# A table by destination node, made inside the edge network's stage instead of in a stage of its own

## The chip, the cores and the metric

The kernel runs on one core of one Trainium2 chip. The metric is the device time of one execution in microseconds (us), given as the median of three runs. The engines are TensorE (PE, with its weight loads PEld), VectorE (DVE), ScalarE (ACT), GpSimd (POOL) and SyncE (SP). SP and ACT issue ordinary DMA transfers; POOL issues the indirect ones, which gather or scatter rows by a list of indices.

## The reference

Four graph layers, each with a residual and a layer norm, on 100,000 nodes of 64 features and 50,000 edges, which are sorted by destination. Only the first matters here:

```python
seg_sum = segment_sum(edge_attr, src, N)          # 50,000 x 32 into 100,000 nodes
seg_max = segment_max(edge_attr, src, N)
cnt = segment_sum(ones, src, N)
h = concatenate([seg_sum, where(cnt > 0, seg_max, 0), seg_sum / maximum(cnt, 1), u[0]])
x = layernorm(x + relu(h @ W1 + b1) @ W2 + b2)
```

The second layer needs, for each node, a normalizing factor from the weights of the edges that end in it. That factor and the position of the node's last edge in the order by destination are the two columns of the table `nd`, one row for each of the 100,000 nodes. The first layer norm's stage reads `nd` and puts it into the rows of `x1`.

## The kernel before, in words

The kernel is a list of stages with a barrier of all engines between them (`build`). Each stage is a block in which every engine has its own program, ordered by semaphores. In order: setup, two radix passes, the tables and totals of order D (edges by destination), `node_table_phase`, `sort_phase` (edges by source, order S), the totals of S, `edge_mlp_phase`, `first_norm_phase`, `message_phase` p1, `conv_phase`, `root_norm_phase`, `message_phase` p3, `norm_message_phase`, `two_norms_phase`.

Edges are padded to EP = 50,176 = NB * TB * P: NB = 98 blocks of TB = 4 tiles of P = 128 edges.

`node_table_phase` (line 877) makes `nd` almost wholly on DVE. PE turns the tables `put` and `root` to 98 rows of 512; DVE ranks the last edges of the nodes in each row, packs them to the left by nine `spread`s (line 1030: five DVE instructions each, on 512 columns), and cuts each row into pieces whose lengths are powers of two. POOL scatters the ten sets of pieces into `packed` in memory (line 976), so that all nodes with edges lie in one list, then gathers for each of 125 partitions the stretch of the list that can hold its 800 nodes (`deg_got`, line 981; where it starts comes from `deg_row_of`, line 969). Ten more `spread`s, on 800 columns, bring each entry to its node, and `copy_predicated` puts them into `fill_nd`, which SP stores. Every instruction of a `spread` waits for the one before. SP fills the table `m0` with its default row meanwhile (`fill_table`), after it has stored a pad of -1 into `packed`.

`sort_phase` (line 1122) is a bitonic sort on DVE. SP fills the table `m1` meanwhile.

`edge_mlp_phase` (line 1380) goes over the 98 blocks, each engine in order:

- POOL gathers the four tiles of block b into one of four buffers (`mlp_got`, line 1420). Before it does, PE must have turned block b - 4 and ACT have kept two columns of it.
- SP loads, for block b, a row of flags and one of inverse counts, each broadcast to 32 partitions, into one of two buffers. It waits for `cat_ready` of block b - 2.
- PE turns the gathered attributes (line 1444), multiplies block b - 1 by W1 (line 1452) and block b - 2 by W2 (line 1461).
- DVE makes the cut row from the flags (line 1516), scans for sums (1517) and for maxima (1519), copies the maxima into `cat` (1521), multiplies sums by inverse counts (1522), and adds b2 for block b - 2 (1530).
- ACT keeps two columns, applies the relu to block b - 1, marks two columns of the result and issues its store.

`message_phase` gathers 392 tiles as well; p3 has an argument `fill`, by which ACT issues a fill of 256 KB a block (`fill_rows`) behind its store, and p1 has none.

`quads` writes an engine's program with a loop over most blocks, `straight` without a loop; `(lag, stage)` means that the stage is done for block k - lag in iteration k.

## Time and profile before

| | |
|---|---|
| three runs | 4928.44, 4933.44, 4936.19 us; median 4933.44 |
| the profiled execution | 4910.64 us, its span 4908.6 us |
| busy | POOL 3203.2 us, DVE 2937.9, PE 2464.1, ACT 811.4 |
| node table's stage | 115.9 to 281.5 us |
| sort | 281.5 to 465.4, totals of S to 483.8 |
| edge network's stage | 484 to 1025 us |
| message stage p1 | 1574 to 2098 us |

Times within the profile are counted from the span's start. The profiled execution is one execution, and its own time lies beside its span; the runs are others. A row of a group of instructions gives the busy time, the mean of one, and the time in which the engine sat idle just before them, with what ended it ("issue" is time in which it waited for nothing that the profile shows). The name of a tile is that of the program, with the buffer's number left out: both `m0` and `m1` are shown as `m`.

### The profile page before, as it was taken

How to read it: one execution, taken by the hardware profiler on the slowest of the kernel's cores; microseconds unless marked ns; L12 is line 12 of the kernel's file. 1: busy time of each engine (PE TensorE's matmuls, PEld its weight loads, DVE VectorE, ACT ScalarE, POOL GpSimd, SP SyncE). 2: the span in 40 equal slices, each digit the busy share in tenths (PEclk: the TensorE clock that was granted, in tenths of full speed). 3: DMA queues.
4: the chain of work that ended last, by engine and by line, in shares of the span. 5: the costliest groups of instructions: out<-in, count | busy, mean ns of one | idle time of the engine just before them, and what ended most of it. 6: DMA issues, size and time to landing. Idle time of an engine off the chain costs nothing. (4 is left out here: it accounts for less than half of the span.)

```text
span 4908.6 us, 49157 instructions
## 1 busy us (share of the span) xinstructions
PE 2464.1 (50%) x8374; PEld 1609.1 (33%) x8374; DVE 2937.9 (60%) x5221; ACT 811.4 (17%) x2019; POOL 3203.2 (65%) x3173
## 2 busy tenths in 40 slices
PE   1001787855554333355565665655555455545554
PEld 0000555522221121133443444434444344332222
DVE  3787888844444444455555888964443566546666
ACT  1000222211111000012222333320000111102222
POOL 0100777767776777766775777737776777757775
PEclk9999998567776555578777777765555555557777
DMA  4673333346665444478887888847776798978887
GB/s 135 234 298 134 58 63 63 63 112 198 206 199 163 102 101 101 103 120 136 138 140 156 272 278 267 258 135 175 174 178 167 130 149 144 135 187 281 283 286 247
DMA packets 960104, 830.20 MB, mean 169 GB/s; under 512 B 607590, under 2 KB 773456, under 8 KB 959241
## 3 DMA queue, kind: packets, MB, share of 16 engines
q10 hardware_dynamic: 532202, 469.58, 30.7%
q0 software_dynamic: 101504, 110.91, 18.1%
q1 hardware_dynamic: 326300, 248.68, 17.7%
q14 instruction: 71, 0.58, 0.0%
q8 instruction: 27, 0.44, 0.0%
HBM read 445.70 MB, written 399.08 MB: 172 GB/s over the span
## 5 line engine op out<-in xcount | busy, mean ns | idle before, releaser
L1584 POOL DMA_INDIRECT p_got<-x,p_get x784 | 789.0, 1006 | 333.9 <-issue 216.7
L1420 POOL DMA_INDIRECT mlp_got<-e_rows,from_i x392 | 404.7, 1032 | 321.4 <-POOLq L165 202.3
L1772 POOL DMA_INDIRECT conv_pair<-sums,conv_get x392 | 392.3, 1001 | 169.2 <-issue 112.4
L1971 POOL DMA_INDIRECT m<-t_staged,S_put_i_table x392 | 401.3, 1024 | 151.8 <-issue 106.6
L1638 PE MATMUL p_turned<-ident,p_msg 128*64 128x128 f32 x784 | 203.5, 415 | 584.2 <-DVE p_msg L1677 582.5
L1971 POOL DMA_INDIRECT m<-l_staged,D_put_i_table x392 | 398.0, 1015 | 150.0 <-issue 111.8
L1971 POOL DMA_INDIRECT m<-l_staged,S_put_i_table x392 | 401.0, 1023 | 140.6 <-issue 111.2
L2396 POOL DMA_INDIRECT n_got<-sums,n_get x392 | 397.5, 1014 | 140.9 <-issue 116.4
L2077 PE MATMUL l_root_ps<-root,l_xt 128*128 128x256 f32 (+1 forms) x846 | 299.3, 521 | 215.3 <-DVE l_pre L2098 215.3
L2077 PEld LDWEIGHTS l_root_ps<-root,l_xt 128*128 128x128 f32 (+1 forms) x846 | 217.6, 272 | 300.6 <-issue 257.4
L1638 PEld LDWEIGHTS p_turned<-ident,p_msg 128*64 128x64 f32 x784 | 105.3, 159 | 631.3 <-issue 491.5
L2590 PE MATMUL t_both<-t_x,ident 128*128 128x512 f32 (+1 forms) x242 | 167.1, 786 | 259.6 <-DMA t_m<-m 239.1
L2256 PE MATMUL l_both<-l_x,ident 128*128 128x512 f32 (+1 forms) x242 | 161.4, 760 | 264.2 <-DMA l_m<-m 236.2
L2464 PE MATMUL n_res<-l3w,n_tot 64*128 64x64 f32 x784 | 190.0, 421 | 206.0 <-DVE n_tot L2514 206.0
L2464 PEld LDWEIGHTS n_res<-l3w,n_tot 64*128 64x128 f32 x784 | 174.2, 325 | 247.5 <-issue 213.6
L1688 DVE TENSOR_TENSOR_SCAN p_tot<-p_flags,p_tot,p_turned 64x512 f32<-64x512 f32 x196 | 248.2, 1266 | 0.0
L1609 ACT ACTIVATE p_feats<-p_got 128x256 f32<-128x256 f32 x196 | 81.6, 416 | 965.1 <-DMA p_got<-x,p_get 965.1
L2267 DVE TENSOR_REDUCE l_stat<-l_both 128x13 f32<-128x832 f32 (+1 forms) x61 | 61.9, 1015 | 274.4 <-PE l_both L2256 274.3
L1907 DVE SCALAR_TENSOR_TENSOR conv_stage<-conv_res,D_root_table,root_b 128x128 f32<-128x128 f32 x392 | 109.8, 343 | 189.9 <-DMA conv_rows<-conv_stage 183.3
L1461 PEld LDWEIGHTS mlp_res<-w,mlp_hid 128*128 128x128 f32 x784 | 187.7, 329 | 98.9 <-issue 98.9
L1668 DVE TENSOR_SCALAR S_end_root_table<-p_got 128x4 f32 (+1 forms) x98 | 18.5, 189 | 309.1 <-DMA p_got<-x,p_get 309.1
L1843 PE MATMUL conv_pt<-ident,conv_pair 128*128 128x128 f32 x392 | 83.1, 349 | 230.2 <-DVE conv_pair L1877 230.2
(412 smaller groups left out, 5970.2 us busy)
## 6 DMA issues: line engine op xcount, KB each, us to landing
m<-fill SPq DMA_DIRECT2D x60, 832.0 KB
l_m<-m ACTq DMA_DIRECT2D x60, 832.0 KB
m<-fill ACTq DMA_DIRECT2D x195, 256.0 KB
t_m<-m ACTq DMA_DIRECT2D x60, 832.0 KB
x<-l_row ACTq DMA_DIRECT2D x60, 442.0 KB, 4.6
l_x<-x ACTq DMA_DIRECT2D x60, 442.0 KB
m<-fill_m SPq DMA_DIRECT2D x60, 429.0 KB
l_m<-m ACTq DMA_DIRECT2D x60, 429.0 KB
```

What stands on the lines that cost most here:

```text
L1420: nc.gpsimd.indirect_dma_start(got[:, q, i, :], None, rows[:, :], bass.IndirectOffsetOnAxis(ap=from_i[:, at:at + 1], axis=0), bounds_check ...
L1461: ins = nc.tensor.matmul(res[:, s, i * D:(i + 1) * D], hid[:, s, i * P:(i + 1) * P], g.w2[:, :], start=True, stop=True)
L1584: nc.gpsimd.indirect_dma_start(got[:, q, i, :], None, table[:, :], bass.IndirectOffsetOnAxis(ap=get[:, at:at + 1], axis=0), bounds_check=l ...
L1638: ins = nc.tensor.transpose(turned[:, s, i * P:(i + 1) * P], msg[:, s, i, :], g.ident[:, :])
L1688: nc.vector.tensor_tensor_scan(tot[:, s, :], flags[:, s, :], turned[:, s, :], tot[:, 1 - s, TB * P - 1:TB * P], ALU.mult, ALU.add).then_in ...
L1772: nc.gpsimd.indirect_dma_start(pair[:, q, i, 0:D], None, table[:, :], bass.IndirectOffsetOnAxis(ap=get[:, at:at + 1], axis=0), bounds_chec ...
L1971: nc.gpsimd.indirect_dma_start(table[:, :], bass.IndirectOffsetOnAxis(ap=o.put_i[:, at:at + 1], axis=0), staged[:, s, i, :], None, bounds_ ...
L2077: ins = nc.tensor.matmul(root_ps[0:p, i * 2 * D:(i + m) * 2 * D], xt[0:m * D, s % 2, i // 2 * p:(i // 2 + 1) * p], g.root1[0:m * D, 0:m * ...
L2256: ins = nc.tensor.matmul(both[0:p, s, a * D:e * D], g.ident[0:p, 0:p], part[0:p, s, a:e, 0:D], start=start, stop=not start)
L2396: nc.gpsimd.indirect_dma_start(got[:, q, i, :], None, sums[:, :], bass.IndirectOffsetOnAxis(ap=get[:, at:at + 1], axis=0), bounds_check=li ...
L2464: ins = nc.tensor.matmul(res[:, s, i * D:(i + 1) * D], tot[:, s, i * P:(i + 1) * P], weight[:, :], start=True, stop=True)
L2590: ins = nc.tensor.matmul(both[0:p, s, a * D:e * D], g.ident[0:p, 0:p], part[0:p, s, a:e, 0:D], start=start, stop=not start)
```

## The change

`node_table_phase` is gone. Its DVE program is cut into steps with a rough price each (the `yield`s below, in nanoseconds), and `edge_mlp_phase` does some of them after each block's own work: the steps on edges in the first blocks until they are done (`NODE_STEP` = 1550 a block), the steps on nodes from block 58. PE's two small steps come in its iterations 5 and 8, POOL's row gather before block 12, its ten scatters before blocks 42 to 51, its big gather before block 55. PE and DVE have no loop in this stage any more.

In the same stage DVE no longer makes the cut row: the totals' stage makes all of them and stores them, and SP loads a third row a block. DVE no longer copies the maxima: ACT does, and PE waits for both. The scan for maxima comes first.

The fills move: `m0` is filled in the sort's stage, and `m1` in the edge stage and in p1, by ACT, a block at a time. The pad's memset, the iotas and the pad's store go to the sort's stage.

```diff
@@ totals_phase
+                    sp.wait_ge(cuts_ready, 1)
+                    sp.dma_start(o.cuts.rearrange("(r n) -> r n", r=NB), cuts[:, :]).then_inc(stored, 16)
+                    sp.wait_ge(stored, 32)
...
+                    nc.vector.tensor_scalar(cuts[:, :], flags[:, :], 1.0, HUGE, ALU.subtract, ALU.mult).then_inc(cuts_ready, 1)
@@ edge_mlp_phase, POOL
+ROW_AT, PIECES_AT, GOT_AT = 12, 42, 55
+NODE_STEP = 1550
...
+                def node_step(blk):
+                    if blk == ROW_AT:
+                        pool.wait_ge(t.put_stored, 16)
+                        pool.wait_ge(t.row_at_ready, 1)
+                        nc.gpsimd.indirect_dma_start(
+                            t.row_of[:, :], None, t.put_rows[:, :], bass.IndirectOffsetOnAxis(ap=t.row_at[:, 0:1], axis=0),
+                            bounds_check=rows_limit, oob_is_err=False).then_inc(t.row_in, 16)
+                    elif 0 <= blk - PIECES_AT < levels:
+                        k = blk - PIECES_AT
+                        level = levels - 1 - k
+                        a, n = starts[level], 1 << level
+                        pool.wait_ge(t.piece_ready, max(k, 1))
+                        nc.gpsimd.indirect_dma_start(
+                            g.packed[:, :], bass.IndirectOffsetOnAxis(ap=t.where[:, level:level + 1], axis=0),
+                            t.unique[:, a:a + n, :].rearrange("p n f -> p (n f)"), None).then_inc(t.piece_sent, 16)
+                    elif blk == GOT_AT:
+                        pool.wait_ge(t.piece_sent, 16 * levels)
+                        pool.wait_ge(t.at_ready, 1)
+                        nc.gpsimd.indirect_dma_start(
+                            t.got[:, :, :].rearrange("p n f -> p (n f)"), None, g.packed[0:own + EP, :],
+                            bass.IndirectOffsetOnAxis(ap=t.at[:, 0:1], axis=0), bounds_check=packed_limit, oob_is_err=False
+                        ).then_inc(t.got_in, 16)
@@ edge_mlp_phase, SP
+                    load_row(sp, o.cuts, cut, rows_in, blk, s)
...
+                sp.wait_ge(t.put_ready, 1)
+                sp.dma_start(t.put_rows, t.put[:, :]).then_inc(t.put_stored, 16)
+                quads(sp, (0, load))
+                sp.wait_ge(t.put_stored, 16)
+                sp.wait_ge(t.table_ready, 1)
+                sp.dma_start(table.rearrange("(p n) c -> p n c", p=ND_P), g.fill_nd[:, :, :]).then_inc(t.stored, 16)
@@ edge_mlp_phase, PE
+                    pe.wait_ge(cat_ready, blk + 1)
+                    pe.wait_ge(most_kept, blk + 1)
...
-                quads(pe, (0, turn_attr), (1, first_product), (2, second_product))
+                straight((0, turn_attr), (1, first_product), (2, second_product), (2, node_step))
@@ edge_mlp_phase, ACT
+                def keep_most(blk, q, turn):
+                    s = q % 2
+                    act.wait_ge(most_ready, blk + 1)
+                    nc.scalar.activation(cat[A:2 * A, s, :], most[:, s, :], ACT.Copy).then_inc(most_kept, 1)
...
-                quads(act, (0, keep), (1, relu), (2, mark), (3, store))
+                quads(act, (0, keep), (0, keep_most), (1, relu), (2, mark), (3, store), (3, fill_part))
+                act.wait_ge(filled, 16 * NB)
@@ edge_mlp_phase, DVE
+                def spread(count, size, bit, fields, per):
+                    ch.link(nc.vector.tensor_scalar(go, here, bit, 1, ALU.logical_shift_right, ALU.bitwise_and))
+                    yield size + 200
+                    ch.link(nc.vector.tensor_scalar(there, here, (1 << (valid_bit + 1)) - 1 - s, None, ALU.bitwise_and))
+                    yield size * 3 // 4
...
+                def node_step(blk, q, turn):
+                    if blk == 4:
+                        find_rows()
+                    elif blk == 8:
+                        find_places()
+                    elif blk == ROW_AT + 3:
+                        count_row()
+                    if blk < GOT_AT:
+                        while spent["edges"] < (blk + 1) * NODE_STEP:
+                            spent["edges"] += next(edge_part, BIG)
+                        assert blk < PIECES_AT or spent["edges"] >= BIG
+                    elif blk >= GOT_AT + 3:
+                        while spent["nodes"] < (blk - GOT_AT - 2) * NODE_STEP or blk == NB - 1 and spent["nodes"] < BIG:
+                            spent["nodes"] += next(node_part, BIG)
...
-                    ch.link(nc.vector.tensor_scalar(cut[:, :], flags[:, s, :], 1.0, HUGE, ALU.subtract, ALU.mult))
...
-                    nc.vector.tensor_copy(cat[A:2 * A, s, :], most[:, s, :])
...
-                quads(dve, (0, scans), (2, finish))
+                straight((0, scans), (2, finish), (0, node_step))
@@ sort_phase
+                nc.gpsimd.memset(g.node_pad[:, :], -1.0).then_inc(padded, 1)
                 nc.gpsimd.iota(edge_i[:, :], [[1, wide]], base=0, channel_multiplier=wide).then_inc(counted, 1)
@@ build
-        node_table_phase(b, g, order_d, nd, fill=(m0, g.fill_m[:, :, :]))
-        b.clear()
-        sort_phase(b, g, order_s, g.from_i, fill=(m1, g.fill_1[:, :, :]))
+        sort_phase(b, g, order_s, g.from_i, fill=(m0, g.fill_m[:, :, :]))
...
-        edge_mlp_phase(b, g, order_s, e_rows, g.from_i, mlp_rows)
+        edge_mlp_phase(b, g, order_s, e_rows, g.from_i, mlp_rows, (m1, g.fill_1, 0), order_d, nd)
...
+        message_phase(b, g, order_d, "p1", x1, R1, D, None, sums1, saved=x1_edges,
+                      fill=(m1, g.fill_1, NB))
```

## Rows read from the trace of the kernel before

**Rows 1.** Timeline of the node table's stage: start us, length us, engine.

```profile
115.86 0.56 POOL L959 IOTA deg_col_i<- 98x512 int32 x1 [111.92 <-ACTq L956]
...
272.77 0.28 SPq L998 DMA_DIRECT2D nd<-fill_nd  x1
...
281.49 0.55 POOL L1190 IOTA sort_edge_i<- 98x512 int32 x1 [88.74 <-POOLq L165]
```

**Rows 2.** Busy us (instructions) of PE, PEld, DVE, ACT, POOL by stretch; clock, DMA share, GB/s.

```profile
116.00:200.00 84.00, 3.95 (x18) 2.91 (x18) 57.04 (x125) 0.00 (x0) 15.47 (x18) 1.00 0.92 337
200.00:281.00 81.00, 0.00 (x0) 0.00 (x0) 60.61 (x58) 0.00 (x0) 0.00 (x0) 1.00 0.07 30
281.00:360.00 79.00, 7.77 (x28) 4.96 (x28) 67.57 (x185) 0.00 (x0) 0.77 (x3) 1.00 1.00 409
484.00:1025.00 541.00, 422.60 (x1372) 281.48 (x1372) 430.70 (x590) 116.23 (x490) 404.71 (x392) 0.82 0.35 61
3261.00:3795.00 534.00, 291.60 (x1176) 226.76 (x1176) 214.65 (x497) 41.08 (x99) 395.22 (x392) 0.50 0.69 171
```

**Rows 3.** Groups of the edge network's stage: busy us, mean ns, idle before, releaser.

```profile
L1420 POOL DMA_INDIRECT mlp_got<-e_rows,from_i x392 | 404.7, 1032 | 321.4 <-POOLq L165 202.3 <-issue 113.9 <-ACT S_w_table L1472 4.6
...
L1517 DVE TENSOR_TENSOR_SCAN mlp_cat<-mlp_flags,mlp_cat,mlp_turned 32x512 f32<-32x512 f32 x98 | 124.2, 1268 | 3.5
L1519 DVE TENSOR_TENSOR_SCAN mlp_most<-mlp_cut,mlp_most,mlp_turned 32x512 f32<-32x512 f32 x98 | 121.8, 1242 | 0.0
...
L1522 DVE TENSOR_TENSOR mlp_cat<-mlp_cat,mlp_inverse 32x512 f32<-32x512 f32 x98 | 66.9, 682 | 1.3
...
L1521 DVE COPY mlp_cat<-mlp_most 32x512 f32<-32x512 f32 x98 | 41.9, 427 | 3.3
L1516 DVE TENSOR_SCALAR mlp_cut<-mlp_flags 32x512 f32<-32x512 f32 x98 | 41.8, 426 | 90.9 <-PE mlp_turned L1444 90.8
L1530 DVE TENSOR_TENSOR mlp_stage<-mlp_res,b 128x256 f32<-128x256 f32 x98 | 41.6, 425 | 7.6 <-PE mlp_res L1461 4.6
```

**Rows 4.** Gathers of the edge stage, p1 and p3: ns, first and last start.

```profile
L1420 POOL DMA_INDIRECT mlp_got<-e_rows,from_i x392: 992/997/1535, 484.5 to 1007.4; - x196
...
L1584 POOL DMA_INDIRECT p_got<-x,p_get x392: 992/997/1251, 1574.2 to 2086.3; - x196
...
L1584 POOL DMA_INDIRECT p_got<-x,p_get x392: 992/997/1253, 3267.9 to 3781.3; - x196
```

**Rows 5.** POOL's group of stage p1.

```profile
L1584 POOL DMA_INDIRECT p_got<-x,p_get x392 | 393.8, 1005 | 143.5 <-issue 107.1 <-DVE p_get L1660 24.3 <-ACT p_feats L1609 12.2
```

**Rows 6.** Node table's stage: POOL's transfers, what waited for got, two DVE groups.

```profile
L969 POOL DMA_INDIRECT deg_row_of<-deg_put_rows,deg_row_at x1: 1568/1568/1568, 125.1 to 125.1; - x1
...
L976 POOL DMA_INDIRECT deg_packed<-deg_unique,deg_where x10: 952/956/1437, 172.0 to 183.9; - x10
...
L981 POOL DMA_INDIRECT deg_got<-deg_packed,deg_at x1: 1283/1283/1283, 191.5 to 191.5; - x1
...
210.10 0.58 DVE L1107 CAST deg_node<-deg_node_i 125x800 f32<-125x800 int32 x1 [32.32 <-DMA deg_got<-deg_packed,deg_at]
...
L1031 DVE TENSOR_SCALAR deg_moved<-deg_shift 125x800 int32<-125x800 int32 (+1 forms) x19 | 9.6, 506 | 0.6
...
L1038 DVE MEMSET deg_pad<- 118x1296 f32 x1 | 1.1, 1138 | 1.3 <-PEq L165 1.3
```

**Rows 7.** Timeline: a gather that starts during a cut.

```profile
518.52 0.40 DVE L1516 TENSOR_SCALAR mlp_cut<-mlp_flags 32x512 f32<-32x512 f32 x1
...
518.63 1.17 POOL L1420 DMA_INDIRECT mlp_got<-e_rows,from_i  x1 [0.30 <-issue]
```

**Rows 8.** First instructions of the stages behind the edge stage, p1 and p3.

```profile
1025.43 0.40 ACTq L2303 DMA_DIRECT2D l_x<-in_x_dram  x1
...
2098.08 0.36 SPq L1780 DMA_DIRECT2D conv_flag_rows<-D_flags_dram  x1
...
3796.04 0.93 SPq L2408 DMA_DIRECT2D n_feats<-x_edges  x2
```

More of the change, by code:

```diff
@@ new lines, with edge_mlp_phase @@
+ROW_AT, PIECES_AT, GOT_AT = 12, 42, 55
+NODE_STEP = 1550
+def edge_mlp_phase(b, g, o, rows, from_i, out, fill, od, table):
+    nc = b.nc
+    with ExitStack() as c:
+        got = b.sb("mlp_got", [P, 4, TB, EROW], F32, c)
+        flags = b.sb("mlp_flags", [A, 2, TB * P], F32, c)
+        inverse = b.sb("mlp_inverse", [A, 2, TB * P], F32, c)
+        cut = b.sb("mlp_cut", [A, 2, TB * P], F32, c)
+        most = b.sb("mlp_most", [A, 2, TB * P], F32, c)
+        cat = b.sb("mlp_cat", [3 * A, 2, TB * P], F32, c)
+        hid = b.sb("mlp_hid", [P, 2, TB * P], F32, c)
+        stage = b.sb("mlp_stage", [P, 2, TB, M0], F32, c)
+        turned = b.ps("mlp_turned", [A, 2, TB * P], F32, c)
+        hidden = b.ps("mlp_hidden", [P, 2, 512], F32, c)
+        res = b.ps("mlp_res", [P, 2, 512], F32, c)
+        small = b.ps("deg_moves", [P, 1024], F32, c)
+        t = NodeTable(b, g, od, c, small[:, :].bitcast(I32))
+        wide, own, levels, valid_bit, starts = t.wide, t.own, t.levels, t.valid_bit, t.starts
+        rows_ps = [small[0:1, 800 + k * NB:800 + k * NB + NB] for k in range(2)]
+        all_ps = [small[0:ND_P, 800 + k * NB:800 + k * NB + NB] for k in range(2)]
+        base_ps = small[0:NB, 800 + 2 * NB:801 + 2 * NB]
+        rows_in = [b.sem(f"mlp_rows_in{s}", c) for s in range(2)]
+        got_in = [b.sem(f"mlp_got_in{q}", c) for q in range(4)]
+        turned_ready = b.sem("mlp_turned_ready", c)
+        kept_ready = b.sem("mlp_kept_ready", c)
+        chain = b.sem("mlp_chain", c)
+        cat_ready = b.sem("mlp_cat_ready", c)
+        hidden_ready = b.sem("mlp_hidden_ready", c)
+        hid_ready = b.sem("mlp_hid_ready", c)
+        res_ready = b.sem("mlp_res_ready", c)
+        stage_ready = b.sem("mlp_stage_ready", c)
+        marked_ready = b.sem("mlp_marked_ready", c)
+        most_ready = b.sem("mlp_most_ready", c)
+        most_kept = b.sem("mlp_most_kept", c)
+        zeroed = b.sem("mlp_zeroed", c)
+        filled = b.sem("mlp_filled", c)
+        sent = [b.sem(f"mlp_sent{s}", c) for s in range(2)]
@@ L964, in _ @@
[L964 removed]
+                limit = pool.to_reg(EP - 1)
                 rows_limit = pool.to_reg(NB - 1)
                 packed_limit = pool.to_reg(own + EP - 1)
[L967 to L971 removed]
@@ L1011, in _ @@
[L1011 to L1018 removed]
+                    ins.then_inc(t.turned, 1)
@@ L1020, in _ @@
             @block.vector
             def _(dve):
-                ch = Chain(dve, chain, 0)
+                end = slice(TB * P - 1, TB * P)
+                ch = Chain(dve, t.chain, 0)
                 ch.step(0)
+                kept, moves, unique, base = t.kept, t.moves, t.unique, t.base
+                nc.vector.memset(cat[0:A, 1, :], 0.0).then_inc(zeroed, 1)
+                nc.vector.memset(most[:, 1, :], 0.0).then_inc(zeroed, 1)
+                dve.wait_ge(t.turned, 2)
+                nc.vector.tensor_copy(t.put[:, :], hidden[0:NB, 0, :]).then_inc(t.put_ready, 1)
```

669 lines of the change are left out of this document (326 added, 343 removed).

## The prediction

> **What bounds the kernel now.** I read the views in this order: where the stage of the node table begins and ends, the busy times by stretch, the groups of instructions of the edge network's stage, and the gathers' first and last starts in the three stages that look alike.
>
> The node table's stage is a stage of its own: its first instruction starts at 115.86 us, its last transfer is issued at 272.77, and the next stage (the sort) starts at 281.49 with the same kind of instruction [rows 1]. Nothing of another stage runs beside it except the fill of m0. DVE is busy 57.0 us in its first half and 60.6 in its second [rows 2], 117.7 together, of 165.6 us. POOL issues 12 indirect transfers there. So the stage is a chain on DVE with two gaps, and a fill that shares the DMA engines.
>
> The edge network's stage (484 to 1025) is bound by POOL. Its 392 gathers are busy 404.7 us, and the 391 steps from the first start, 484.5, to the last, 1007.4, take 522.9, or 5.35 us for the four of a block [rows 3, 4]. DVE works 4.46 us a block there (0.43 + 1.27 + 1.24 + 0.43 + 0.68 + 0.43) and sits idle 90.9 us ahead of the cut, waiting for PE [rows 3]. So DVE has some 0.9 us a block to give without a change of anything, and the change needs more than that.
>
> The gathers of message stage p1 have the same form, and take 1005 ns in the mean where those of the edge stage take 1032 [rows 3, 5]. p1 issues its 392 in 512.1 us, 5.24 a block; p3, which has a fill of 256 KB a block on ACT's queue as the edge stage and p1 will have, takes 513.4 [rows 4].
>
> **The change part by part.** *The removed stage.* From 115.86 to 281.49: -165.6 us. All of it goes, the barrier at its end too, since the sort reads nothing of the node table and its own start stands where this stage's stood.
>
> *Sort.* It gets the fill of m0 in place of that of m1: 60 transfers of 429 KB for 60 of 832. With the larger fill the DMA engines were at a share of 1.00 from 281 to 360, and DVE was still busy 67.6 of 79 us [rows 2], so I give the smaller one nothing. If that cover failed, the fill would have to outlast a DVE chain that ends 176 us after the stage's start; it is half as long as one that did not. The memset of the pad now stands on POOL ahead of the three iotas for which DVE waits. DVE took 1.14 us for it [rows 6]; POOL's own time is not in the trace. Bounds 0 (DVE has two memsets of its own first) and 2.3 (twice DVE's); I take 1.2, near the row.
>
> *Totals.* One tensor_scalar of 98x512 on DVE; the tensor_scalar of 32x512 takes 0.43 [rows 3]. The store of it goes out behind that of the inverse while DVE goes on to the roots: +0.5.
>
> *Edge stage, POOL.* It is the bound, so everything in its queue counts. Added: row_of 1.57, ten pieces 10.1 (1.44 and nine of 0.96), got 1.28, and 0.3 of issue behind each of the 12: 16.6 us [rows 6]. Taken away: what DVE's cut and copy did to the gathers. A gather that starts at 518.63, 0.1 us after a cut began, takes 1.17 us and not 1.00 [rows 7]. Against p1 the stage loses 522.9 - 512.1 = 10.8 us this way over 196 such DVE instructions, 0.055 each. The node steps bring some 35 of this kind (19 masks of L1031, the copies and casts from and to SBUF): +2. The fill: p3 less p1, +1.3 [rows 4]. POOL's last gather then starts 16.6 - 10.8 + 2 + 1.3 = +9.1 us later, counted from the stage's start.
>
> The Trainium skill ("SBUF — State Buffer", section "SBUF: two separate sides") says of this that a DVE copy in a two-port mode locks GpSimd out of the port with which it writes descriptors, for the whole instruction. The trace agrees in kind. Of the 83.7 us of cut and copy only 10.8 reached the gathers [rows 3, 4], so the lock costs what of it a gather's start falls into, and not the whole duration.
>
> *Edge stage, waits in POOL's queue.* row_of, at block 12, waits for DVE's block 8, ten pieces from block 42 on for a DVE list that is written to be done by then, got at block 55 for the last piece, issued 4 blocks (21 us) before. Behind each wait stand the gathers. Where it stands now, got was issued 7.6 us after the last piece [rows 6], so 21 are enough. POOL comes to block 12 three blocks after its gathers of block 8, some 14 us after their data landed; DVE, late by what find_rows costs (below), would finish block 8 about then: 0 to 3 us, I take 1. got reads 1.2 MB; its issue started at 191.5 and DVE could begin on it at 210.1 [rows 6]. Gathers behind it may land late by these 18.6 us. POOL may be three blocks (15.7 us) ahead of PE, which covers most: 0 to 10, counting what DVE then lacks in time, I take 1.
>
> *Edge stage, DVE.* It loses cut and copy (0.86 a block) and keeps 3.62; with the gaps that is 3.65. Its node steps: 117.7 less the pad memset is 116.5 us of instructions, 121 with gaps of 0.03. By the written budget (1550 units a block, and the lengths of the steps), 58 us of them fall in blocks 0 to 34 and 63 in blocks 58 to 96, 1.66 and 1.61 a block. So DVE needs 5.31 and 5.26 us a block there, against POOL's 5.24 to 5.28: even, within what the rows can tell. DVE also loses some 5 us once, at block 4, where find_rows waits for PE's product that PE issues only in its iteration 5. Blocks 35 to 57 have no node steps (slack of 1.6 each), so what DVE has lost by then is made up; only what it falls behind in the last 39 blocks is left at the end, about 3 us (39 x 0.02, one step of up to 3 us in block 96, and the late got).
>
> *Edge stage, the others.* ACT gets a copy of 32x512 and the fill's issue; it was busy 116 of 541 us, PE 423 [rows 2]. PE waits for ACT's copy as well as for DVE's product. The maximum's scan is now first, so the copy (0.4 to 0.7 us) runs beside the second scan and the product (1.27 + 0.68): hidden. If it were not, 0.7 would delay PE, and PE has 1 us a block. SP issues three rows a block and not two, and at the start it stores the turned table before the first rows; POOL needs nothing of DVE before block 4, so a late start of 3 us is hidden.
>
> *Edge stage, its end.* From the last gather's start to the next stage it takes 18.0 us [rows 4, 8]. Added: the fills' landing, for which p3's end is 14.8 and p1's 11.8 after their last gather [rows 4, 8]: +3; DVE's backlog +3; less 0.8 for cut and copy. The store of the node table (8.7 us from issue to the next stage [rows 1]) goes out after DVE's block 96, more than 10 us before the end: nothing; without that cover 8.7. Sum for the stage: 9.1 + 1 + 1 + 5.2 = +16. Bounds: +5 (the 16.6 less 10.8, with nothing for lock, fill, waits and backlog, less 0.8) and +28 (waits of 3 and 10).
>
> *p1.* It gets a fill. p3 against p1: 1.3 of pace and 3.0 of end, partly p3's own second store; I take +3, bounds 0 and 4.3. At p3's DMA share of 0.69 POOL keeps its pace [rows 2, 4].
>
> **Sum.** -165.6 + 1.2 + 0.5 + 16 + 3 = -144.9. The profiled execution took 4910.6 us (span 4908.6), which gives 4765.7. The median of the three runs is 22.8 above the profiled execution; with the same distance the forecast is 4788.5, rounded to 4788.
>
> **The rivals.** *DVE becomes the bound.* For: the two paces lie within 0.1 us, every node step waits for the one before, and DVE now waits for ACT and PE at more places. Against: 1.6 us a block is what the steps took alone in the stage before, and the middle blocks are free. If each of the 35 first and 39 last blocks costs DVE 0.65 us more, the first 23 us are made up in the middle (23 blocks of 1.6) and the last 25 are not. Then -144.9 + 25 = -120, or 4813. It decides once a block's node steps cost more than the 1.6 that POOL leaves.
>
> *The lock in full.* By the rows one DVE instruction in SBUF costs POOL 0.055 us. If each of the 35 held a gather back for its whole length (some 17 us: L1031 9.6 [rows 6], and the copies of 512 and 800 columns, at that row's rate, about 7), POOL ends 15 us later: 4803. The same time comes if the big gather got holds the queue for its 18 us with no slack left. The rule of the Trainium skill named above ("SBUF — State Buffer", "SBUF: two separate sides"), read strictly, gives this rival.
>
> *Slower: the mask rows come late.* SP may load the rows of block b only when DVE is done with block b-2, now three loads and beside a fill. With a block of T us they have 2T - 3.2 us to land. This decides the time when landing takes longer than 7.4 us (T = 5.3). To eat 165 us, T has to grow to 7.0, so landing must take 10.8 us. Against it: p3 loads its rows beside the same fill at a DMA share of 0.69 and still keeps 5.25 a block [rows 2, 4].
>
> *The stage removed gives nothing*, since its work was hidden: excluded by rows 1, nothing else ran there. What is left of this is that DVE's node steps are all exposed again (121 us on the edge stage): 4788 + 118 = 4906, if DVE could not use its waits at all. Against it stand the 90.9 us of idle and the 83.7 of cut and copy that leave DVE [rows 3].
>
> **Chances.** Forecast 0.64; DVE the bound 0.20; the lock or got in full 0.08; DVE's node steps mostly exposed 0.03; slower 0.03; within 0.2% (10 us, about what a measurement of this kernel can tell from no change) 0.02. The range: from 4770 (edge stage at +5, p1 at 0, sort at 0, and 4 us of spread between runs as the three show) to 4826 (DVE the bound, and got late by its worst, 10, with 3 on top at block 12). The forecast's own range is 4774 to 4803, by the bounds of the edge stage and of p1. Faster 0.95, same 0.02, slower 0.03.
>
> **What would show it.** Right: the sort starts near 116 us; POOL's gathers in the edge stage have a mean near 1.01 us and their last start 532 us after the first; DVE's idle before the maximum's scan still has PE as its releaser in blocks 35 to 57; conv starts 3 us later relative to p1's first gather. Wrong: POOL waiting for ACT or PE in long stretches (DVE bound), DVE waiting for the mask rows, or a gap in the gathers behind block 12, 42 or 55.

## The result, and the profile after

The changed kernel took 4804.04 us (median of three runs, 4803.15 to 4804.21) where the kernel before took 4933.44. The ratio is 0.973, with a 95% interval of 0.9714 to 0.9746: 129 us less. The profiled execution took 4803.15 us (span 4801.4), against 4910.64 (span 4908.6) before. The forecast of 4788 is 16 us too low; the time lies in the range, and 1 us above the likeliest case's own range of 4774 to 4803.

The table has the length of each stage, from an instruction at its start to the one at the next stage's start (in the edge stage from the first gather's start to the last one's, and from there to the load of `l_e`, which starts 0.4 us behind the instruction of [rows 8]).

```
us               before   after  changed_again  before_again  psum_and_order
(same chip as)     -        -        group 1        group 2       group 2
D totals->sort   180.9     15.4      15.3           182.0          15.3
sort             183.9    186.8     186.7           184.0         186.2
S totals          19.1     18.8      18.7            19.1          19.3
edge, gathers    522.9    539.7     539.4           524.2         529.0
edge, end         18.5     22.7      22.8            18.3          23.1
norm of m0       548.3    547.4     551.4           547.8         551.9
p1               523.9    525.4     524.4           525.0         525.5
conv             586.5    604.0     581.8           602.3         602.1
root norm        589.8    582.7     580.7           584.3         582.7
p3               521.6    519.8     522.6           518.3         519.4
norm messages    552.9    573.6     542.9           567.5         569.4
last stage       559.7    562.6     560.5           558.3         561.8
```

The stages that the change touches (the first five rows and p1) sum to -140.3 us between the two profiled executions; the forecast had -144.9. The rest of the distance lies in stages that the change does not touch, and there mainly in two, conv (+17.5) and the norm of the messages (+20.7); what these two do is shown under the kernel before, itself.

**The node table's stage is gone, and the sort has new work in front.** Timeline of the changed kernel at the sort's start (start us, length us, engine, line, operation; in brackets idle time before it and what ended it):

```profile
117.88 1.18 POOL L1419 MEMSET node_pad<- 118x1296 f32 x1 [113.95 <-POOLq L167]
...
119.01 0.55 POOL L1420 IOTA sort_edge_i<- 98x512 int32 x1
...
119.89 0.40 DVE L1520 TENSOR_SCALAR sort_bit_i<-sort_part_i 128x1 int32<-128x1 int32 x5 [1.35 <-POOL sort_upper_i L1422]
120.25 0.56 POOL L1424 IOTA node_pos_i<- 98x512 int32 x1
...
120.58 1.33 DVE L1521 TENSOR_SCALAR sort_low_i<-sort_edge_i 98x512 int32<-98x512 int32 x1
```

The sort starts at 117.88 where the node stage started at 115.86 [rows 1]. DVE waits 1.35 us for POOL, whose first iota is behind the memset of 1.18; in the kernel before the same wait was 0.23. Then its mask takes 1.33 us while POOL makes the node table's iotas; in the kernel before it took 0.42.

**The edge stage: the gathers are as slow as before.** The groups of the changed kernel's edge stage, first gather to last (busy us, mean ns, idle time before and its releasers), and the tile's row with the first and last start:

```profile
L1026 POOL DMA_INDIRECT mlp_got<-e_rows,from_i x392 | 404.8, 1033 | 320.1 <-issue 316.4 <-ACT S_w_table L1112 3.4 <-PE mlp_turned L1065 0.3
...
L1327 DVE TENSOR_TENSOR_SCAN mlp_most<-mlp_cut,mlp_most,mlp_turned 32x512 f32<-32x512 f32 x97 | 122.9, 1267 | 76.7 <-PE mlp_turned L1065 69.1 <-issue 3.9 <-DMA mlp_inverse<-S_inverse_dram 0.9
...
L1332 DVE TENSOR_TENSOR mlp_cat<-mlp_cat,mlp_inverse 32x512 f32<-32x512 f32 x96 | 65.5, 683 | 3.3
...
L1117 ACT ACTIVATE mlp_cat<-mlp_most 32x512 f32<-32x512 f32 x97 | 61.0, 629 | 256.4 <-DVE mlp_most L1327 256.4
...
L1007 POOL DMA_INDIRECT packed<-deg_unique,deg_where x10 | 10.5, 1052 | 3.1 <-issue 3.1
L999 POOL DMA_INDIRECT deg_row_of<-deg_put_rows,deg_row_at x1 | 1.3, 1262 | 0.3 <-issue 0.3
L1013 POOL DMA_INDIRECT deg_got<-packed,deg_at x1 | 1.2, 1248 | 0.3 <-issue 0.3
```

```profile
L1026 POOL DMA_INDIRECT mlp_got<-e_rows,from_i x392: 992/997/1907, 323.5 to 863.2; - x196
```

Read it against [rows 3, 4]. The mean gather is 1033 ns, and it was 1032: cut and copy are gone from DVE, and the mean did not fall. The twelve added transfers cost 13.0 + 3.7 of issue = 16.7 us (16.6 were forecast), and none waited: each has only the issue time ahead of it. 522.9 + 16.7 = 539.6, and the loop is 539.7: in sum it is longer by the transfers alone (the experiments show two smaller shares that cancel).

DVE still sits idle 76.7 us ahead of its first scan, and 69.1 of these end with PE. But that is the sum of a stage with three parts: 5.3 us of it lie in blocks 1 to 34, 56.3 in blocks 35 to 57, which have no node steps, and 9.8 in blocks 58 to 97 (the rest stands ahead of block 0). Beside node steps DVE is nearly full, as the prediction said. In blocks 5 to 20 its first scan starts some 10 us after the block's last gather, where no_node_steps (below) has 3.6 to 5.4. POOL's four buffers cover that: it waited 0.3 us for PE in the whole loop.

**Which DVE instruction the gathers meet.** For each gather longer than 0.997 us (the median) I took the DVE instruction that ran at its start, and added up what was above 0.997 (the columns are the three kinds with most of it):

```
us above 0.997 (gathers)  sum    cut         copy        product
before                    14.1   6.24 (41)   2.55 (16)   4.75 (31)
after                     14.2   -           -           9.84 (39)
```

The product, DVE's third instruction of the block (cat times the inverse counts, both in SBUF), now holds twice as much as before. DVE's node instructions of all kinds hold 3.8 us together. The split is not the same in every execution: in a second profile of the kernel before (before_again, below) the product has 7.4 us, the cut 4.8 and the copy 2.9. One such meeting, on the timeline of the changed kernel:

```profile
708.78 0.68 DVE L1332 TENSOR_TENSOR mlp_cat<-mlp_cat,mlp_inverse 32x512 f32<-32x512 f32 x1
708.83 1.50 POOL L1026 DMA_INDIRECT mlp_got<-e_rows,from_i  x1 [0.30 <-issue]
```

**The end of the edge stage.** Timeline of the changed kernel behind the last gather:

```profile
868.10 0.28 SPq L1048 DMA_DIRECT2D nd<-fill_nd  x1
...
870.01 0.39 ACTq L1138 DMA_DIRECT2D mlp_rows<-mlp_stage  x1
870.43 1.68 ACTq L2820 DMA_DIRECT2D m<-fill  x1
...
876.86 0.39 ACTq L1138 DMA_DIRECT2D mlp_rows<-mlp_stage  x1
876.87 0.42 DVE L1340 TENSOR_TENSOR mlp_stage<-mlp_res,b 128x256 f32<-128x256 f32 x1 [4.90 <-DMA mlp_rows<-mlp_stage]
...
885.48 0.39 ACTq L2387 DMA_DIRECT2D l_x<-in_x_dram  x1
```

From the last gather at 863.2 to the next stage at 885.5 it is 22.3 us, against 18.0 [rows 4, 8]. DVE waits 4.9 us for the edge rows' store of 870.01, which was issued behind the node table's store (781 KB at 868.10) and ahead of a fill: its buffer came free only at 876.9.

### The profile page after: what moved, and what is told of

The parts are those of the page before. It is cut to its first block and busy times, and to the rows that moved or that the text cites. A ratio compares the mean times of both kernels' runs of the same rounds, so it can differ in the third digit from the quotient of the medians.

```text
span 4801.4 us, 49155 instructions
## 1 busy us (share of the span) xinstructions
PE 2476.1 (52%) x8374; PEld 1610.9 (34%) x8374; DVE 2849.0 (59%) x5027; ACT 872.0 (18%) x2117; POOL 3202.8 (67%) x3174
## 5 line engine op out<-in xcount | busy, mean ns | idle before, releaser
L1026 POOL DMA_INDIRECT mlp_got<-e_rows,from_i x392 | 404.8, 1033 | 320.1 <-issue 316.4
```

Source lines behind the costliest of these rows:

```text
L1026: nc.gpsimd.indirect_dma_start(got[:, q, i, :], None, rows[:, :], bass.IndirectOffsetOnAxis(ap=from_i[:, at:at + 1], axis=0), bounds_check ...
```

## The experiments

The first four kernels shared one chip, the next four a second, the last four the first chip again (the kernel before there: 4894.3 us). Each ratio is against the kernel before on the same chip.

**The change once more.** 

> The changed kernel once more, for a second profile and a firmer ratio. The profiled execution of before lay 23 us under its median, and conv_phase and norm_message_phase, whose code is the same, were 17.5 and 20.7 us longer in the trace of the changed kernel. If that is the spread of these stages between executions, this profile shows them at other lengths (570 to 610 us each) while the edge network's stage repeats to within 3 us (first gather to last start 539.7, to the next stage 22). If it comes of the change (tensors in other places of memory), both stages are long again in this profile, within 3 us of 604.0 and 573.6. Ratio 0.973 to 0.975 either way.

4751.03 us against 4898.73, ratio 0.9698 (0.9681 to 0.9715), so 147.7 us. The stages touched have the lengths of the first measurement within 1 us each. What differs is conv and the norm of the messages (table above). The ratio was expected at 0.973 to 0.975; its interval only touches that of the first measurement (0.9714 to 0.9746), and no run settles which of the two is nearer the truth.

**The mask rows and ACT's copy alone**, on the kernel before, with the scan for maxima first as in the change; the node table's stage stays.

```diff
-                    ch.link(nc.vector.tensor_scalar(cut[:, :], flags[:, s, :], 1.0, HUGE, ALU.subtract, ALU.mult))
...
-                    nc.vector.tensor_copy(cat[A:2 * A, s, :], most[:, s, :])
...
+                    nc.scalar.activation(cat[A:2 * A, s, :], most[:, s, :], ACT.Copy).then_inc(most_kept, 1)
...
+                    load_row(sp, o.cuts, cut, rows_in, blk, s)
```

> The kernel before with one part of the change alone: mask rows from memory, the maximum's scan first, its copy on ACT; node table and fills as before. Theory of the prediction (cut and copy on DVE hold the gathers back, and nothing else does): the gathers' mean falls from 1032 to about 1005 ns and the stage from first gather to last start from 522.9 to about 513 us, the kernel 9 us faster (ratio 0.998). Rival: the product of sums and inverse counts, a tensor_tensor with both inputs in SBUF, holds them back as well; it was in line with gathers already, and without cut and copy it meets them more often: mean above 1020 ns, 518 us or more, ratio 0.999 to 1.000.

4886.4 us, ratio 0.9973 (0.9964 to 0.9982). The loop went from 522.9 to 520.3 us. Gathers 1026 ns in the mean, 11.7 us above 0.997 in all, and 11.6 of these at the product (48 gathers). This is the clean form of the finding: 84 us of DVE work taken off the stage gave back 2.6 (3.9 against the loop of before_again), since the gathers met the product instead. The whole kernel is 12.3 us faster, more than the 9 of the theory. Loop and end (17.7 for 18.5) hold 3.4 of these; there is no profile of the kernel before on this chip that could place the rest.

**The product with one operand in PSUM.** ACT copies the inverse counts into free partitions of a PSUM tile of the changed kernel, before it copies the block's maxima.

```diff
-        turned = b.ps("mlp_turned", [A, 2, TB * P], F32, c)
+        both_ps = b.ps("mlp_turned", [2 * A, 2, TB * P], F32, c)
+        turned, inverse_ps = both_ps[0:A], both_ps[A:2 * A]
...
+                    nc.scalar.activation(inverse_ps[:, s, :], inverse[:, s, :], ACT.Copy).then_inc(inverse_kept, 1)
...
-                    nc.vector.tensor_tensor(cat[2 * A:3 * A, s, :], cat[0:A, s, :], inverse[:, s, :], ALU.mult
+                    nc.vector.tensor_tensor(cat[2 * A:3 * A, s, :], cat[0:A, s, :], inverse_ps[:, s, :], ALU.mult
```

> The changed kernel with the inverse counts copied to PSUM by ACT (32x512 a block), so that DVE's product has one input in SBUF and not two. If that product holds the gathers back (in the changed kernel 9 to 10 of the 14 us that gathers take over 0.997 us start beside it), the gathers' mean falls from 1033 to 1010 ns or less, first gather to last start from 539.7 to 530 or 531, and the kernel is 9 us faster than the changed one. If what is held back comes of the node steps, whose two-port instructions start beside gathers too, the mean stays above 1025 and the time as it is, within 3 us. Should ACT's additional 0.63 us a block sit on the path, it is slower.

4737.63 us, ratio 0.9676 (0.9661 to 0.9691). Groups of its edge stage and the tile's row:

```profile
L1028 POOL DMA_INDIRECT mlp_got<-e_rows,from_i x391 | 395.1, 1010 | 319.6 <-issue 313.8 <-ACT S_w_table L1114 4.9 <-PE mlp_turned L1067 0.9
...
L1339 DVE TENSOR_TENSOR mlp_cat<-mlp_cat,mlp_turned 32x512 f32<-32x512 f32 x96 | 65.5, 682 | 3.3
```

```profile
L1028 POOL DMA_INDIRECT mlp_got<-e_rows,from_i x392: 992/997/1985, 322.3 to 852.5; - x196
```

The product itself takes the same 682 ns. The gathers' mean falls to 1010 ns, 5.6 us above 0.997 in all, and less than 0.1 of it stands at the product. That is not because the two meet less: 52 gathers start while the product runs, and they take 0.997 us in the mean, where in the change 48 start beside it and take 1.20. The loop is 530.2 us, 9.2 less than in the change on the same chip. The first reason is shown: the product's second operand in SBUF is what held the gathers.

**The fill of m1 in the sort, too**, none in the edge stage and p1: SP issues it behind that of m0 (`fill_table(sp, filled2, *fill[2:4])`, and `fill_part` taken off ACT's list).

> The changed kernel with the fill of m1 taken out of the edge stage and p1 and put behind that of m0 in the sort's stage. The prediction priced the fills at 1.3 + 3 in the edge stage and at 3 in p1. Expected from that: edge stage 4 us shorter (most of it at its end, where DVE waited 7.2 us for the landing of stores), p1 1.5 to 3 shorter; the sort then has 76 MB to fill at some 400 GB/s, 190 us beside a chain of 176, so the sort's stage gets 5 to 15 longer. Sum between 7 faster and 10 slower than the changed kernel. Rival (fills cost nothing in the loops): edge stage shorter by its end alone, and everything else as it is.

4780.58 us, ratio 0.9759 (0.9746 to 0.9772). The sort grew by 29 us, to 215.9, and the kernel by as much; 5 to 15 were expected. The edge loop is 536.7 against 539.4, p1 524.4 against 524.4. So the fill costs at most 3 us beside the gathers and 29 where it has to fit in the sort. The end hardly moved (22.3 for 22.8), though no fill is left in the stage. Its timeline, with the node table's store and the edge rows' store behind it:

```profile
894.75 0.28 SPq L1048 DMA_DIRECT2D nd<-fill_nd  x1
896.07 0.39 ACTq L1138 DMA_DIRECT2D mlp_rows<-mlp_stage  x1
...
903.42 0.42 DVE L1339 TENSOR_TENSOR mlp_stage<-mlp_res,b 128x256 f32<-128x256 f32 x1 [5.25 <-DMA mlp_rows<-mlp_stage]
```

DVE waits 5.25 us for that store with no fill near it, so the fills are not what delays it.

**The kernel before, itself.** 

> The kernel before as a run of its own, for a second profile of it and for the spread of the same program on one chip. Ratio 1.000, within 0.002. Stages that POOL paces (edge, first norm, p1, p3) within 1 us of the first profile; the middle stages conv_phase and norm_message_phase, if they vary by themselves, anywhere from 575 to 605 and 540 to 575 us; if they come out at 586 and 553 again, within 2, the differences seen between programs are of the programs.

4935.07 against 4934.41, ratio 0.9998 (0.9987 to 1.001). Its conv is 602.3 us and its norm of the messages 567.5, where the profiled kernel before had 586.5 and 552.9. DVE's row of conv in the two profiles, first the kernel before as first profiled:

```profile
L1907 DVE SCALAR_TENSOR_TENSOR conv_stage<-conv_res,D_root_table,root_b 128x128 f32<-128x128 f32 x392 | 109.8, 343 | 189.9 <-DMA conv_rows<-conv_stage 183.3 <-PE conv_res L1859 6.2
```

and in this run:

```profile
L1907 DVE SCALAR_TENSOR_TENSOR conv_stage<-conv_res,D_root_table,root_b 128x128 f32<-128x128 f32 x392 | 109.8, 343 | 208.2 <-DMA conv_rows<-conv_stage 204.8 <-PE conv_res L1859 3.3
```

The same busy time; the wait for a store's landing is 21.5 us longer. The two stages move by 15 us each with no change of the kernel at all. Over all profiles they go by the chip: in the eight of the first chip, the one of parts_only among them, conv takes 575 to 584 us and the norm of the messages 542 to 549; in three of the second chip (no_node_steps, whose later stages read an empty table, left out) 601 to 602 and 566 to 569. The chip of the first measurement is not known. The stages that POOL paces were expected to repeat within 1 us and moved by 0.5 to 3.3.

**Without the node table's steps**: the changed kernel with POOL's, DVE's and PE's `node_step` left out of their lists, so the table of nodes is not made and only the edge stage can be compared.

> The changed kernel without the table of nodes: no node steps on DVE and PE, none of POOL's 12 transfers, the store of the table writes its default rows. So the later stages read a table without data; only the edge stage is compared. By the prediction's sum first gather to last start falls from 539.7 by 16.6 (the transfers) and 2 to 3 (node instructions that hold gathers back), to about 520.5, what parts_only has; the end gets 0 to 3 shorter. Rival, DVE's node steps pace part of the stage: it falls by more than 22.

The edge loop took 520.6 us, the end 21.8 (one execution). So the steps cost 19.1 us of loop in the change, 16.7 of it the transfers; the other 2.4 are a difference in what the gathers meet (a mean of 1027 ns here, 1033 in the change, over 392 gathers). And 520.6 is the 520.3 of the mask rows and the copy alone.

**Cut and copy back on DVE**, in the changed kernel:

```diff
+                    nc.vector.tensor_scalar(cut[:, s, :], flags[:, s, :], 1.0, HUGE, ALU.subtract, ALU.mult).then_inc(cut_made, 1)
...
+                    nc.vector.tensor_copy(cat[A:2 * A, s, :], most[:, s, :]).then_inc(most_kept, 1)
```

> The changed kernel with the cut row made by DVE from the flags again and the maxima copied by DVE, SP loading two rows: 0.86 us a block more on DVE. DVE then needs 4.51 us a block by itself and some 6.1 where it has node steps, against POOL's 5.3. If the prediction's account of DVE is right (1.66 and 1.61 us of node steps over 35 and 39 blocks, 23 blocks free), about 0.8 us is lost in each of the 74: 28 us in the first part, of which the free blocks give back some 18, and 30 in the last: edge stage 35 to 50 us longer, ratio 0.978 to 0.982. Rival (DVE had more room, as its 69 us of waits for PE say): 15 us longer or less.

4839.93 us, ratio 0.9807 (0.9786 to 0.9828). Its groups:

```profile
L1027 POOL DMA_INDIRECT mlp_got<-e_rows,from_i x391 | 412.7, 1055 | 339.0 <-issue 314.7 <-PE mlp_turned L1065 20.1 <-ACT S_w_table L1112 4.3
```

```profile
L1321 DVE TENSOR_SCALAR mlp_cut<-mlp_flags 32x512 f32<-32x512 f32 x94 | 41.5, 442 | 35.1 <-PE mlp_turned L1065 32.4 <-DMA mlp_inverse<-S_inverse_dram 0.3
```

This is what DVE as the bound looks like. POOL waits 20.1 us for PE, where it waited 0.3, DVE's idle time falls from 76.7 to 35.1, and the stage goes on for 40.4 us behind the last gather, as DVE is so far behind. Loop 568.3 and end 40.4 are 28.6 and 17.7 us more than in the change, 46.3 together, within the 35 to 50 expected from the prediction's account of DVE. Some 9 of the 28.6 are longer gathers (1055 ns for 1033), the rest is mainly POOL's waiting. So cut and copy are what the node steps displaced: the edit was needed above all for room on DVE, and the gathers had the smaller share of it.

**Operand in PSUM, pad behind the iotas, fill with no lag.** The kernel of inverse_in_psum; the memset of the pad moves behind the three iotas that DVE awaits, and `(3, fill_part)` becomes `(0, fill_part)`.

> The version that the experiments point to: inverse counts in PSUM, the pad's memset behind the iotas for which DVE waits in the sort, and the fill of a block issued in the iteration in which its gather is used and not three later. Expected against the changed kernel: loop 9 us shorter (as measured), sort 1.3 to 2.5, the end of the edge stage 2 to 5 (DVE waited 7 us for stores that stood behind fills): 12 to 17 us faster, ratio to the kernel before 0.966 to 0.967. If the earlier fill only moves the wait, the end stays at 23 us.

4783.92 against 4934.41, ratio 0.9693 (0.9675 to 0.971). The sort is 186.2 us, 0.5 less than the change's, and the edge's end 23.1. DVE no longer waits for the memset, but it then meets it: the mask took 1.11 us and the small one behind it, `sort_sign` of 128x7, 1.28, where the kernel before has 0.17. Neither edit paid, and the ratio misses the 0.966 to 0.967 expected.

**The last four**, on one chip. First the reference, the kernel of inverse_in_psum again. 

> The same kernel as inverse_in_psum, as the reference of this group: the changed kernel with the inverse counts copied by ACT into PSUM, so that DVE's product reads one operand in SBUF. Before it stood at 0.9676 of the kernel before. Expected 0.966 to 0.970; edge stage 530 us from first gather to last, 23 us from there to the next stage, sort 186.6 us from its start to the next stage's.

4736.59 us, ratio 0.9682 (0.9659 to 0.9704), loop 529.3, end 23.3, sort 186.7.

The fills of the last four blocks issued in the first four:

```diff
-                    fill_rows(act, fill, blk, filled)
+                    if not isinstance(blk, int) or blk < NB - 4:
+                        fill_rows(act, fill, blk, filled)
+                    if isinstance(blk, int) and blk < 4:
+                        fill_rows(act, fill, NB - 4 + blk, filled)
```

> The kernel of psum_again, with the fills of the last four blocks of the edge stage issued in its first four blocks instead, so that none is issued in the last 20 us of the stage. If the stage's end is long (22 to 23 us against 18 before) because the last stores of the edge rows land behind fills on the same DMA engines, the end falls to 18 to 20 us and the kernel is 3 to 5 us faster. If it is long because of DVE's last node step and the store of the node table, nothing moves. Either way the loop stays at 530 us, within 1.

4740.93 us, ratio 0.9687 (0.9668 to 0.9705). The loop stayed at 530.0 as expected; the end is 21.5, 1.8 less and not 3 to 5, and the kernel as a whole is not faster. The timeline of its end:

```profile
859.68 0.28 SPq L1050 DMA_DIRECT2D nd<-fill_nd  x1
...
861.00 0.39 ACTq L1144 DMA_DIRECT2D mlp_rows<-mlp_stage  x1
...
868.29 0.42 DVE L1350 TENSOR_TENSOR mlp_stage<-mlp_res,b 128x256 f32<-128x256 f32 x1 [5.19 <-DMA mlp_rows<-mlp_stage]
```

With no fill near it, the store of 861.00 still holds DVE up for 5.19 us, as in fills_in_sort. What is left ahead of it in the rows is the node table's store, issued 1.3 us before it. The kernels without that store in the stage have the short ends: 18.5 (18.3 again) in the kernel before, 17.7 in parts_only. No_node_steps, which has the store (issued 2.5 us ahead of its last gather) but no node instructions on DVE, has 21.8. That speaks for the store. But none of these kernels differs from the change by the store alone, so this half is argued, not shown.

POOL's node work later in the sort, behind `pool.wait_ge(x_ready, 1)`, some 47 us into the stage:

```diff
-                nc.gpsimd.memset(g.node_pad[:, :], -1.0).then_inc(padded, 1)
...
+                pool.wait_ge(x_ready, 1)
+                nc.gpsimd.memset(g.node_pad[:, :], -1.0).then_inc(padded, 1)
                 nc.gpsimd.iota(g.node_col_i[:, :], [[1, wide]], base=1, channel_multiplier=0).then_inc(node_counted, 1)
```

> The kernel of psum_again, with POOL's memset of the pad and its iotas and memset for the node table issued in the sort only after DVE's first part, some 35 us behind the sort's start, and not ahead of and beside DVE's first small instructions. If those POOL instructions hold up DVE's casts and masks of integers in SBUF (1.33 us for one that took 0.42 alone), the sort falls from 186.6 to 184 to 185 us, less what they now cost the compare steps beside which they run (DVE's two-input forms, if these suffer too, about 1 us). If only the wait for the memset counted, it falls by 1.2 to 1.4 us. The fill of m0 starts 35 us later and should still end before the sort does; if it doesn't, the sort grows.

4732.28 us, ratio 0.9665 (0.9648 to 0.9682). The sort is 184.3 us, 2.4 less than in psum_again, and nearly the 183.9 of the kernel before. The mask with nothing of POOL's beside it:

```profile
119.23 0.42 DVE L1529 TENSOR_SCALAR sort_low_i<-sort_edge_i 98x512 int32<-98x512 int32 x1
```

> Both edits together on the kernel of psum_again: 5 to 7 us faster than it if the two readings hold, ratio to the kernel before about 0.966 where psum_again has 0.9675; the same as psum_again if neither does.

4739.41 us, ratio 0.9676 (0.9655 to 0.9698), so the 5 to 7 us did not come, with a sort of 184.2 and an end of 22.2. The stages have what the two edits gave; in the whole the four kernels can't be told apart, as the intervals of their ratios overlap. The lowest, pads_late, beats the kernel before by 3.35%. Its interval touches that of the change on the same chip (0.9681 to 0.9715) at the edge. By stages it is 11.4 us of loop and 2.4 of sort below the change.

## Why the prediction was right, and where it was not

The mechanism was right where it mattered most: the stage goes whole, POOL still bounds the edge stage, and DVE has just the room for the node steps. One step of the sum was wrong, what taking cut and copy away would give. Term by term:

- *The removed stage*, -165.6: right. From the totals' first instruction to the sort's it went from 180.9 to 15.4, which is -165.5.
- *Sort*, +1.2 with bounds 0 and 2.3: it was +2.9, above the bound. The wait for the memset was there (1.35 us for 0.23, so 1.1, near the 1.2 taken). The term missed that POOL's other iotas and memset for the node table run beside DVE's first small instructions and stretch them; pads_late shows it, with 2.4 us back. The fill of m0 cost next to nothing, as forecast: with those instructions moved, the sort is 0.4 us above the kernel before.
- *Totals*, +0.5: -0.3.
- *Edge stage, POOL*, +9.1: it was +16.8. This is where the largest error lies: the term "Taken away: what DVE's cut and copy did to the gathers", -10.8. The loop's loss was rightly read as DVE's doing. But it was divided evenly over cut and copy, and the product got nothing. The gathers met the product for 4.75 us even before, and when cut and copy left, for 9.84. The step should have asked which DVE instructions held gathers, one by one, and what they would meet next: the mask rows and the copy were worth -2.6 (parts_only) and not -10.8. With the product taken out as well the loop is 530.2 and 529.3, and the forecast's 532 for the last gather's start is met with an edit that the change does not have. The other parts held: the twelve transfers were right to 0.1 us, the node steps' hold on the gathers came to 2.4 (no_node_steps) for 2, and -2.6 + 16.7 + 2.4 leave 0.3 of the 16.8 for the fill, which fills_in_sort puts at 2.7 at most and the forecast at 1.3.
- *Edge stage, waits*, +1 and +1: 0. No transfer of the node table waited; DVE's list kept its times. The rows behind the big gather got did land late, as the prediction said they might: PE sat idle 11.7 us and DVE 12.4 ahead of block 55 (8.5 in changed_again), and POOL's buffers covered it.
- *Edge stage, DVE*, "even, within what the rows can tell": right. It kept pace, nearly full beside node steps and with 56.3 of its 76.7 us of idle in the blocks without. The rival that makes DVE the bound did not come, and cut_and_copy_back shows its face: with the 0.86 us a block of cut and copy added, it is there, by the amount that this account gives.
- *Edge stage, its end*, +5.2: +4.3, from other parts. DVE had no backlog at the last gather (it waited 0.27 us for PE at 868.29). The fills' landing gave 0.5 to 1.8 (fills_in_sort against changed_again, all_three against pads_late, fills_done_early against psum_again), not 3. The store of the node table was put at nothing, as it goes out more than 10 us before the end. It did (868.10, 17 us before the next stage), but it stands ahead of the edge rows' store, whose landing held DVE 4.9 us: its own landing is hidden, and what it seems to do to the stores behind it is not. That it is this store is argued, as said above.
- *p1*, +3: +1.5 and, on the chip of changed_again, +0.5. The lower bound was nearer.

Sum of the terms -144.9, of what they measured -140.3 (the sort 1.7 over, the totals 0.8 under, the edge stage 5.1 over, p1 1.5 under). The loop's error of 7.7 was partly paid by the waits, the end and p1 that did not come, so the sum looks better than its parts.

That 4788 and 4804 lie only 16 us apart is in part luck: it is what is left of larger errors that cancel. The terms were 4.6 us too good. What the change does not touch was 32.8 us longer in the profile after, most of it conv and the norm of the messages (17.5 and 20.7); before_again has them as long in the kernel before, and changed_again short in the changed one. Against it stands the distance of 22.8 us between profiled execution and median, which the forecast carried over from the kernel before: it came to 0.9. With the kernel before on the same chip the change gave -147.7 us, 2.8 more than the sum.

Of the signs that the prediction named, the sort's start (117.9 us), DVE's idle time in blocks 35 to 57 with PE as its releaser, and the absence of gaps in the gathers came true. The mean of 1.01 us and the last start at 532 did not (1.033 and 539.7), and p1 was longer by 1.5 and not 3.

Of the rivals, *the lock in full* stands nearest in time (4803) and is not what happened: the node table's instructions held gathers for 1.6 us at most of any kind (`deg_moved`) and 3.8 in all, and POOL did not wait because of got. *The mask rows late* did not come: DVE waited 0.9 us in all for the rows.

## What to carry to other kernels

When instructions of one engine hold up another in small pieces, list what each kind holds before you credit an edit: taking one kind away lets the next one meet the same gathers, and here only the last kind's removal paid. Work moved into a stage that another engine bounds is nearly free as long as it fits what that engine leaves (0.86 us a block more did not), but its transfers in the bound engine's queue count in full, and its last large store had better go out well before the stage's own last stores. Read idle time by part of a stage: a sum over the whole hides the part in which an engine is full. Compare stages, not only totals, when the change is small beside what untouched stages do from chip to chip (some 20 us each for two of them here).

## What the hardware did that was not expected

*A DVE product with both inputs in SBUF delays the issue of an indirect transfer.* A gather that started 0.05 us after the product began took 1.50 us and not 1.00, and the product's 39 meetings cost 9.84 us; with one input in PSUM, and the same 682 ns of DVE, 52 meetings cost less than 0.1. The Trainium skill ("SBUF — State Buffer", section "Who interferes with whom") says that a DVE instruction with two SBUF inputs contends with a GpSimd instruction that reads SBUF, and infers that the writing of descriptors is not touched by it. The first half agrees with the loop's 9.2 us if a transfer whose offsets are a tile in SBUF counts as such a reader. For these transfers the inference does not hold as it stands: their issue is delayed. Whether the reading of the offsets or the writing of the descriptors waits, no run here separates.

*DVE's small integer instructions are stretched by POOL's iotas and memsets.* The mask of 98x512 takes 0.42 us alone, 1.33 beside POOL's iotas (the change), 1.11 beside its memset and iota (psum_and_order).

*The granted clock fell at another time in each execution, and the pace stayed.* Windows of the edge stage, the kernel before, the changed one, and the kernel before again (busy us and instructions of PE, PEld, DVE, ACT, POOL; clock, DMA share, GB/s):

```profile
484.00:790.00 306.00, 239.79 (x766) 159.08 (x766) 245.18 (x335) 65.30 (x275) 235.99 (x229) 1.00 0.36 61
...
804.00:1007.00 203.00, 157.98 (x532) 106.03 (x531) 165.10 (x227) 45.01 (x190) 156.99 (x152) 0.55 0.36 63
```

```profile
323.00:363.00 40.00, 22.34 (x78) 13.92 (x76) 25.43 (x40) 8.23 (x27) 30.86 (x29) 1.00 0.34 72
363.00:863.00 500.00, 385.00 (x1274) 255.70 (x1274) 423.36 (x530) 164.78 (x547) 385.94 (x374) 0.54 0.56 126
```

```profile
486.00:586.00 100.00, 72.25 (x234) 46.56 (x234) 76.34 (x105) 20.28 (x85) 76.99 (x76) 1.00 0.35 57
606.00:1010.00 404.00, 321.98 (x1051) 214.58 (x1052) 331.61 (x452) 88.84 (x375) 312.60 (x301) 0.53 0.38 63
```

The kernel before has the higher of the two levels, 2.4 GHz, until some 320 us into the stage in its first profile and for some 100 us in its second; the changed one has it for 40 us in its first profile and for some 140 in its second. So the moment of the fall is no property of the change. In the first profile of the kernel before PE is busy 0.78 of the time at either level, and POOL issues 229 transfers in 306 us and 152 in 203; in the changed one it issues 374 in 500. That is one in 1.34 us each time: with POOL as the bound, the clock costs this stage nothing that these rows can show. In the stage's first 40 us PE was busy 0.56 of the time in the changed kernel and 0.54 in the kernel before, so the rows don't say what sets the moment.
